# Turning part of the Mamba drives through TensorE, and the attention rows and mask of a fused Mamba and window-attention kernel

**Profile.** The page is one execution under the profiler, slowest core; times in us unless marked ns, Lnnn a source line. Parts: engine busy times, 40 slices in busy tenths (PEclk is TensorE's granted clock), DMA queues, the critical chain, the costliest instruction groups (busy, mean ns, idle before and its releaser), DMA issues.

```text
span 3921.5 us, 110568 instructions
## 1 busy us (share of the span) xinstructions
PE 3707.5 (95%) x43392; PEld 2518.5 (64%) x43392; DVE 3319.6 (85%) x3407; ACT 2915.4 (74%) x6890; POOL 3241.5 (83%) x2370
## 2 busy tenths in 40 slices
PE   7889989988789999999999999999999999999997
PEld 2333333333377777777777777777767777777775
DVE  4999999999688888888888887888878888788885
ACT  7555445553388887888888887888878888888885
POOL 3888888888698888888888888888888888888883
PEclk8999998998899999999999999999999999999999
DMA  1221222212100000000000000000000000000001
GB/s 68 73 76 70 76 71 75 76 71 83 50 16 2 16 3 2 17 2 16 3 6 13 2 16 2 6 13 3 16 2 6 13 2 16 2 6 2 2 3 44
DMA packets 31567, 102.12 MB, mean 26 GB/s; under 512 B 4676, under 2 KB 6600, under 8 KB 30928
## 3 DMA queue, kind: packets, MB, share of 16 engines
q1 hardware_dynamic: 31056, 95.05, 7.0%
HBM read 90.32 MB, written 4.72 MB: 24 GB/s over the span
## 4 chain that ended last, share of the span: by engine, by line
PE 68%; issue 2%; ACT 2%; DVE 0%; POOL 0%; POOLq 0%; ACTq 0%; DVEq 0%
PE ps L1116 17%; PE ps L1043 13%; PE ps L1105 9%; PE ps L1054 8%; PE ps L1093 7%; PE ps L1141 5%; PE ps L1154 3%; PE ps L1078 2%; PE ps L1065 1%; PE ps L1123 1%; PE ps L1129 1%; ACT prob L1246 0%; PE ps L1023 0%; ACT mixed L1255 0%; ACT w_qk L1175 0%
## 5 line engine op out<-in xcount | busy, mean ns | idle before, releaser
L1521 POOL TENSOR_TENSOR resid<-resid,sq 128x1024 f32<-128x1024 f32 x384 | 910.8, 2377 | 3.4 <-DVE sq L1376 2.9
L626 POOL TENSOR_TENSOR read<-state,c_row 128x1024 f32<-128x1024 f32 x256 | 719.8, 2831 | 153.9 <-DVE state L588 84.9
L1543 POOL TENSOR_TENSOR resid<-resid,rnorm 128x1024 f32<-128x1024 f32 x384 | 725.0, 1904 | 18.1 <-POOL rnorm L1535 0.4
L1116 PE MATMUL ps<-mixed,w_vo 128*128 128x128 f32 x6144 | 720.7, 276 | 3.0 <-ACT mixed L1255 2.8
L1116 PEld LDWEIGHTS ps<-mixed,w_vo 128*128 128x128 f32 x6144 | 711.5, 193 | 12.9 <-issue 4.6
L1043 PE MATMUL ps<-w_qk,xs_parts 128*128 128x512 f32 x2304 | 634.6, 411 | 35.4 <-issue 18.1
L1246 ACT ACTIVATE prob<-ps,stat 128x64 f32<-128x64 f32 x3072 | 653.5, 385 | 0.7 <-DVE stat L1396 0.5
L1376 DVE TENSOR_TENSOR sq<-ps,rope_l 128x1024 f32<-128x1024 f32 x384 | 462.4, 1204 | 101.5 <-ACT sq L1208 101.2
L393 PE MATMUL mamba_ps<-read,ident 128*128 128x512 f32 x1024 | 509.6, 638 | 15.4 <-POOL read L626 15.4
L1389 DVE TENSOR_TENSOR resid<-ps,rope_l 128x1024 f32<-128x1024 f32 x384 | 464.3, 1209 | 66.9 <-ACT sq L1208 59.7
L1043 PEld LDWEIGHTS ps<-w_qk,xs_parts 128*128 128x128 f32 x2304 | 412.4, 191 | 148.6 <-issue 73.8
(11 more groups left out here) (138 smaller groups left out, 5676.8 us busy)
## 6 DMA issues: line engine op xcount, KB each, us to landing
c_row<-c_rows SPq DMA_DIRECT2D x128, 512.0 KB, 3.6
w_stage<-w_qk_hbm SPq DMA_DIRECT2D x12, 512.0 KB, 4.7
vo_stage<-w_v_hbm SPq DMA_DIRECT2D x6, 512.0 KB, 3.7
vo_stage<-w_o_hbm SPq DMA_DIRECT2D x6, 512.0 KB, 4.6
xn<-x_hbm SPq DMA_DIRECT2D x4, 512.0 KB, 6.6
kept<-resid SPq DMA_DIRECT2D x8, 256.0 KB, 4.4
resid<-kept SPq DMA_DIRECT2D x8, 256.0 KB, 4.0
out_hbm<-resid SPq DMA_DIRECT2D x8, 256.0 KB, 2.0
```

Of the source, the lines that this page charges most:

```text
L626: pool.tensor_tensor(read[:, h, g % 2, :], state[:, h, g % 2, :], c_row[:, g % C_AHEAD, :], ALU.mult).then_inc(done[f"rd{h}"], 1)
L1116: last = pe.matmul(bank[:, 0:P], w_vo[:, l % 2, head_at(place_h), :], mixed[:, odd, place_h, :], start=place_h == 0, stop=place_h == HEADS ...
L1521: pool.tensor_tensor(qk[:, tile % 2, cols], qk[:, tile % 2, cols], sq[:, 1 + part, :], ALU.add).then_inc(done[f"rotated{part}"], 1)
L1543: pool.tensor_tensor(heads, heads, norms, ALU.mult).then_inc(done[f"normed{part}"], 1)
```

**Old kernel.**

| | us |
|---|---|
| median of 3 runs | 3920.66 (3914.4 to 3925.08) |
| span of the profiled execution | 3921.5 |
| TensorE (PE) busy | 3707.5 (95%) |
| VectorE (DVE) busy | 3319.6 (85%) |
| GpSimd (POOL) busy | 3241.5 (83%) |
| ScalarE (ACT) busy | 2915.4 (74%) |

**Reference program.**

```python
# Mamba, per sequence and direction: 256 inner channels (d), 16 states (n)
dt = softplus(dt @ W_dt.T + b_dt);  A = -exp(A_log)
def step(h, inp):
    dt_t, u_t, B_t, C_t = inp
    h = h * exp(dt_t[:, :, None] * A) + (dt_t * u_t)[:, :, None] * B_t[:, None, :]   # decay, drive
    y = einsum('bdn,bn->bd', h, C_t)
    return h, y
...
# attention, 16 heads of 64, windows of 32 tokens that see themselves and the window before
mask = (it < jb) | (it > jb + w) | (jb == -1)
sim = where(mask, -max, einsum('bhwie,bhwje->bhwij', bq, bk2) * QK_SCALE)
out = einsum('bhwij,bhwje->bhwie', softmax(sim, -1), bv2)
...
for i in range(6):
    x = attn_layer(shift_tokens(x), ...) + x
    x = ffn_layer(shift_tokens(x), ...) + x
```

**Patch.** In the Mamba part, states 2, 5, 8, 11 and 14 get their drive in another way. Once for each sequence TensorE turns dt*x and B so that tokens lie on partitions; for each such state ScalarE scales the turned dt*x by the column of B (8 instructions of 128x256), TensorE turns the product back into PSUM (8 transposes for each half), and the scan reads it there. VectorE has no multiplication for these states, and TensorE spreads no row for them. The stage lists of the Mamba part are new, and so is the choice of PSUM banks.

In the layers, TensorE turns the rows of a tile once and not a second time shifted by 32 tokens; the shifted rows come by two DMA transfers from the turned ones. The two mask products of 33x128 weights become eight of 33x32. Some semaphores are merged, and the program is built with a smaller DMA scratch.

```diff
-DRIVE_IN_PSUM = (4, 9, 10, 11, 14, 15,)
+DRIVE_IN_PSUM = (4, 10, 15)
+DRIVE_TURNED = (2, 5, 8, 11, 14)
+DRIVE_SPREAD = tuple(n for n in range(D_STATE) if n not in DRIVE_TURNED)
+TURNS_BY_STATE = 4
...
     for name, k in pe:
         other = 1 - pair
-        if name == "b":
-            pair = k % 2
-            take("b", k, [2 * pair, 2 * pair + 1], ("sc1", k))
-            if k % D_STATE in DRIVE_IN_PSUM:
-                take("dr0", k, [2 - 2 * pair, 3 - 2 * pair], ("sc0", k))
+        if name in ("b", "p0", "p1"):
+            pair = other
+            take(name, k, [2 * pair, 2 * pair + 1], (("sc1" if name == "b" else f"sc{name[1]}", k),))
+            if name == "b" and k % D_STATE in DRIVE_IN_PSUM:
+                take("dr0", k, [2 - 2 * pair, 3 - 2 * pair], (("sc0", k),))
...
+        dtx_t = sb("dtx_t", [P, SEQ // P, D_INNER])
+        drive_t = sb("drive_t", [P, SEQ // P, D_INNER])
+        b_t = sb("b_t", [P, 2, SEQ // P, D_STATE])
...
         def drive_of(h, g):
 
+            if g % D_STATE in DRIVE_TURNED:
+                first = SLOTS[f"p{h}", g][0]
+                return ps[:, first:first + 2, :]
             if h:
...
+                def turn_dtx(q):
+                    def stage(s):
+                        after(pe, ("tx0", s), ("tx1", s))
+                        to = free(f"tt{q}", s)
+                        for j in range(2):
+                            for h in range(HALVES):
+                                first = (2 * q + j) * P
+                                last = pe.transpose(to[:, (2 * j + h) * P:(2 * j + h + 1) * P], dtx[:, s % 2, h, first:first + P],
+                                                    ident[:, :])
+                        last.then_inc(done[f"tt{q}"], 1)
+                    return stage
+
+                def turn_b(s):
+                    after(pe, ("abc0", s), ("abc1", s))
+                    to = free("tb", s)
+                    for j in range(SEQ // P):
+                        last = pe.transpose(to[:, j * D_STATE:(j + 1) * D_STATE], x_dbl[0:D_STATE, j * P:(j + 1) * P],
+                                            ident[0:D_STATE, 0:D_STATE])
+                    last.then_inc(done["tb"], 1)
+
+                def turn_drive(h):
+                    def stage(g):
+                        after(pe, ("td", g))
+                        free(f"p{h}", g)
+                        to = drive_of(h, g).rearrange("p c n -> p (c n)")
+                        for j in range(SEQ // P):
+                            last = pe.transpose(to[:, j * P:(j + 1) * P], drive_t[:, j, h * P:(h + 1) * P], ident[:, :])
+                        last.then_inc(done[f"p{h}"], 1)
+                    return stage
...
+                def take_turned(q):
+                    def stage(s):
+                        after(act, (f"tt{q}", s), ("td", D_STATE * (s - 1) + LAST_TURNED))
+                        act.copy(dtx_t[:, 2 * q:2 * q + 2, :], bank(f"tt{q}", s).rearrange("p (j n) -> p j n", j=2)
+                                 ).then_inc(done[f"at{q}"], 1)
+                    return stage
+
+                def take_b(s):
+                    after(act, ("tb", s), ("td", D_STATE * (s - 2) + LAST_TURNED))
+                    act.copy(b_t[:, s % 2, :, :], bank("tb", s)[:, 0:SEQ // P * D_STATE].rearrange("p (j n) -> p j n", n=D_STATE)
+                             ).then_inc(done["ab"], 1)
+
+                def drive_turned(g):
+                    s, n = divmod(g, D_STATE)
+                    k = DRIVE_TURNED.index(n)
+                    before = D_STATE * s + DRIVE_TURNED[k - 1] if k else D_STATE * (s - 1) + LAST_TURNED
+                    after(act, *[(f"at{q}", s) for q in range(TURNS_BY_STATE)], ("ab", s), ("p0", before), ("p1", before))
+                    for j in range(SEQ // P):
+                        last = act.activation(drive_t[:, j, :], dtx_t[:, j, :], ACT.Identity, scale=b_t[:, s % 2, j, n:n + 1])
+                    last.then_inc(done["td"], 1)
...
-                        after(dve, (f"dec{h}", g), (f"dr{h}", g), (f"rd{h}", g - 2))
+                        after(dve, (f"dec{h}", g), (f"p{h}" if g % D_STATE in DRIVE_TURNED else f"dr{h}", g), (f"rd{h}", g - 2))
...
-    rows = sb("rows", [P, 2, 2, P])
+    rows = sb("rows", [P, 2, P])
+    rows_back = sb("rows_back", [P, 2, P])
...
+    def shifted_back(eng, tile):
+
+        eng.wait_ge(rows_shifted[tile % 2], 32 * (tile // 2 + 1))
...
+            def shift_rows(tile):
+                l, t, odd = place(tile)
+                after(sp, ("copy_rows", tile))
+                if tile >= 2:
+                    after(sp, ("mix", tile - 2))
+                before = (tile - 1 if t % SEQ_TILES else tile) % 2
+                sp.dma_start(rows_back[WINDOW:P, odd], rows[0:P - WINDOW, odd]).then_inc(rows_shifted[odd], 16)
+                sp.dma_start(rows_back[0:WINDOW, odd], rows[P - WINDOW:P, before]).then_inc(rows_shifted[odd], 16)
...
-                first = column(t * P)
-                for back in (WINDOW, 0):
-                    to = bank[:, 0:P] if back else bank[:, P:2 * P]
-                    last = pe.transpose(to, xa[:, first - back:first - back + P], ident[:, :])
-                last.then_inc(done["row_turn"], 1)
+                pe.transpose(bank[:, 0:P], shifted(xa, t * P, P), ident[:, :]).then_inc(done["row_turn"], 1)
...
                     rows_h = slice(64 * h, 64 * h + WINDOW + 1)
-                    pe.matmul(ps[:, S + h, :], sight_rows[rows_h, int(t % SEQ_TILES == 0), :], sight_hidden[rows_h, :],
-                              start=True, stop=False, skip_group_check=True)
+                    for w in range(WINDOWS):
+                        queries = slice(w * WINDOW, (w + 1) * WINDOW)
+                        pe.matmul(ps[queries, S + h, :], sight_rows[rows_h, int(t % SEQ_TILES == 0), queries], sight_hidden[rows_h, :],
+                                  start=True, stop=False, skip_group_check=True)
...
+                shifted_back(pe, tile)
                 banks = [turn_free("mix", tile, w) for w in range(WINDOWS)]
-                for own in range(2):
+                for own, of in enumerate((rows_back, rows)):
                     for w in range(WINDOWS):
                         rows_w = slice(w * WINDOW, (w + 1) * WINDOW)
-                        last = pe.matmul(banks[w], rows[rows_w, tile % 2, own, :], prob_t[rows_w, tile % 2, :, own, :],
+                        last = pe.matmul(banks[w], of[rows_w, tile % 2, :], prob_t[rows_w, tile % 2, :, own, :],
                                          start=own == 0, stop=own == 1)
...
-                act.copy(rows[:, tile % 2, :, :], turn_bank("row_turn", tile)[:, 0:2 * P].rearrange(
-                    "p (b n) -> p b n", b=2)).then_inc(done["copy_rows"], 1)
+                    shifted_back(act, tile - 1)
+                act.copy(rows[:, tile % 2, :], turn_bank("row_turn", tile)[:, 0:P]).then_inc(done["copy_rows"], 1)
...
-    nc = bacc.Bacc("TRN2", target_bir_lowering=False, num_devices=1)
+    nc = bacc.Bacc("TRN2", target_bir_lowering=False, num_devices=1, dynamic_dma_scratch_size=1024)
```

More of the change, by code:

```diff
@@ L33 @@
 MAMBA_PE = [
[9 rows of a table removed]
-MAMBA_ACT = [
[10 rows of a table removed]
-MAMBA_DVE = [
[10 rows of a table removed]
-MAMBA_POOL = [
[6 rows of a table removed]
-MAMBA_SP = [
-    (1, 2, "cd"), (1, 3, "cd"), (1, 4, "cd"), (1, 5, "cd"), (1, 6, "cd"), (1, 7, "cd"), (1, 8, "cd"), (1, 9, "cd"),
-    (1, 10, "cd"), (1, 11, "cd"), (1, 12, "cd"), (1, 13, "cd"), (0, None, "cst"), (1, 14, "cd"), (1, 15, "cd"),
-    (0, 0, "cd"), (0, 1, "cd")]
-DRIVE_IN_PSUM = (4, 9, 10, 11, 14, 15,)
[12 rows of a table added]
+MAMBA_ACT = [
[12 rows of a table added]
+MAMBA_DVE = [
[10 rows of a table added]
+MAMBA_POOL = [
[6 rows of a table added]
+MAMBA_SP = [
[3 rows of a table added]
+DRIVE_IN_PSUM = (4, 10, 15)
+DRIVE_TURNED = (2, 5, 8, 11, 14)
+DRIVE_SPREAD = tuple(n for n in range(D_STATE) if n not in DRIVE_TURNED)
+TURNS_BY_STATE = 4
 FRONT_PE = [
-    (0, "nm", 0), (0, "nm", 1), (0, "nv", 0), (0, "nv", 1), (0, "nm", 2), (0, "nm", 3), (0, "nv", 2), (0, "nm", 4),
-    (1, "nv", 3), (2, "nm", 5), (2, "nv", 4), (4, "nm", 6), (4, "nv", 5), (10, "nm", 7), (10, "nv", 6), (13, "nv", 7)]
+    (0, "nm", 0), (0, "nm", 1), (0, "nv", 0), (0, "nv", 1), (0, "nm", 2), (0, "nv", 2), (0, "nm", 5), (0, "nm", 4),
+    (0, "nv", 5), (0, "nv", 4), (0, "nm", 3), (0, "nv", 3), (0, "nm", 6), (0, "nm", 7), (0, "nv", 6), (0, "nv", 7)]
 FRONT_ACT = [
[8 rows of a table removed]
[7 rows of a table added]
+    (24, "naf", 5), (25, "naf", 6), (25, "naf", 2), (26, "naf", 7), (45, "naf", 3)]
 FRONT_DVE = [
[4 rows of a table removed]
[4 rows of a table added]
 FRONT_POOL = [
-    (0, "nr", 0), (0, "nr", 1), (0, "nr", 2), (0, "nr", 3), (0, "nr", 4), (0, "nr", 5), (2, "nr", 6), (4, "nr", 7)]
+    (0, "nr", 0), (0, "nr", 1), (0, "nr", 2), (0, "nr", 4), (0, "nr", 3), (0, "nr", 7), (0, "nr", 5), (0, "nr", 6)]
```

(101 more changed lines are left out.)

**Estimate beforehand.** The prediction took VectorE to bound the Mamba part, with TensorE close behind and becoming the limit after the change, and TensorE to bound the layers. 3921 - 45 (Mamba) - 25 (layers) = 3850 us, range 3795 to 3905.

**After the run.** New time over old: 0.998, so close to no change.

| | before | after |
|---|---|---|
| median of 18 runs, us | 3924.05 (3914.22 to 3928.45) | 3914.8 (3907.07 to 3926.47) |
| ratio after / before | | 0.998, 95% interval 0.9972 to 0.9988 |
| span of the profiled execution, us | 3921.5 | 3921.5 |
| TensorE / VectorE / ScalarE / GpSimd busy, us | 3707.5 / 3319.6 / 2915.4 / 3241.5 | 3716.7 / 3307.3 / 3035.4 / 3178.6 |

The kernel is about 9 us faster, where 71 us were forecast. The two profiled executions have equal spans, since the one after was a little slower than its median and the one before a little faster; so the traces tell where time moved, and the medians tell how much is left.

The account below looks back on a forecast made before the run.

Parts of the forecast that it names:

- nearly all on the path: Layers: dropping one transpose of two in each of 192 tiles saves 25 us, nearly all of it shortening the kernel.
- VectorE is relieved of 96 us: Mamba part: 5 of 16 states lose both drives, 80 instructions of about 1.2 us, leaving VectorE about 845 us.
- One transpose of two saves 0.13 us per tile, 25 us: Layers, row transposes: a pair takes 0.27 us, so dropping one in each of 192 tiles saves 25 us in all.
- The eight narrow mask products overlap, so no change: Layers, mask: eight narrow products overlap as the score products do, so the mask stays at 0.39 us.
- The shifted rows, now by transfers, land well before the mix: Layers: the transferred shifted rows should arrive well before the mix, which waits for the softmax; no time was added.
- TensorE nets 70 us of work there, becomes the limit and gets a higher clock: Mamba part: some 100 us of transposes come, 30 us of row products go; TensorE near 990 us, granted clock above 0.92.
- The Mamba part gets 45 us shorter, half of what VectorE saves: Mamba part, up to about 1060 us: expected 45 us shorter, with ScalarE's extra 140 us hidden.
- The way to a slower kernel that was named: Mamba part: TensorE keeps gaps and low clock, 1140 us there, 80 more; kernel near 3975 us; chance of slower 0.08.

**Why the prediction was wrong.**

The prediction was 3850 us: 45 us less in the Mamba part, 25 us less in the layers. Measured were 3914.8 against 3924.05 us, 9 us less. In the two profiled executions the Mamba part ended 12.5 us sooner, and the rest took 12.4 us longer (2923.8 against 2911.4 us). Two steps failed.

**The layers, "nearly all on the path".** The main cause here is that the change takes work from TensorE, but the time comes back as stops where one block of 256 fetched instructions ends and the next has not come. These idle times are 34 us after and 4 us before; without the difference the layers would be some 18 us shorter, by an estimate from these two numbers and the 12.4 us. Where the blocks are cut in the layers depends on every instruction ahead of them, and the new Mamba part has 1601 TensorE instructions more. With the old layers behind the new Mamba part the kernel took 3943.5 us, and with 48 useless small products put between them, which restore the old place of the cuts, 3914.9 us. In the kernel before, 32 such products ahead of the layers cost 42 us (3965.2 against 3923.3 us). The new layers stop as much from either of two places tried (34 and 35 us), and at 3914.8 and 3917.2 us they are no faster than the old ones cut well; no run has the new layers without these stops. The prediction summed durations and had no term for the supply of instructions. In the score burst 256 instructions go in 1.3 us at the fastest, and at the stops the transfer of a block began 2.2 to 2.9 us before TensorE went on, so a cut in a bad place stops it. The Trainium skill, page "Runtime: NRT & Kernel Launch", section "Instruction fetch mechanics", says that instructions come in blocks of 16 KiB, 256 instructions, and that crossing a boundary is mostly hidden. The blocks agree with the trace (352 transfers for 90,265 records before); "mostly hidden" holds for the kernel before (4 us) and for the old layers put back to its place (6 us), and not for the others (18 to 35 us).

**The Mamba part, "VectorE is relieved of 96 us", of which half was to show.** The main cause here is that scans which read both inputs from SBUF now wait for GpSimd: of the 94 us that the drives gave back, 79 were lost again. TensorE, with more work, is a second limit beside it.

Point by point:

- *One transpose of two saves 0.13 us per tile, 25 us.* Near in size for the stage itself: from the start of the row transposes to the next stage TensorE took 42.1 us before and 21.6 us after. But the transposes of the heads around them took 386.0 us instead of 373.5, so 12 of these 20 us came back there; why is not shown.
- *The eight narrow mask products overlap, so no change.* Their overlap was right, and better than forecast: from the start of the mask to the first score 61.8 us before and 43.5 us after. But they put 12 more instructions ahead of the 256 of the scores, so the burst is longer. With two mask products again, and all else as changed, the idle time ahead of the scores was 24 us instead of 32, and the kernel took 3918.75 us, 4 us more: the mask alone is nearly even. That run also shifts where the blocks are cut, so what the longer burst costs by itself is not shown.
- *The shifted rows, now by transfers, land well before the mix.* Held: TensorE took 380 us from the start of the mix to the next stage, against 376 us before.
- *VectorE is relieved of 96 us in the Mamba part.* This is the step that failed there. The drives did fall by 94 us, but 79 us came back: 64 scans with both inputs in SBUF rose from 2.27 to 3.33 us in mean, and 8 subtractions from 1.2 to 2.6 us, because they wait for a GpSimd instruction under way. In all 46 scans that took over 2.4 us one was under way at the start, and the scan was longer by what that had left to run, less 0.12 us. With GpSimd's read-out product replaced by a memset, which reads nothing, scans and subtractions were 2.39 and 1.2 us and the kernel took 3874.5 us; 32 scans beside a memset took 2.29 us at most, and the seven beside a product that was left took 3.3 us. How much of these 40 us is owed to the scans, and how much to the shorter read-out, is not shown. Before, such scans hardly waited (79 of 80 took under 2.3 us, the longest 2.43) and GpSimd's products were the ones held up (2.83 us in mean, against 2.54 after). That the scans of turned states, which follow one another without a multiplication between, let GpSimd always have work under way is my reading of the timelines; no run isolates it. The Trainium skill, page "SBUF — State Buffer", section "SBUF: two separate sides", says that VectorE operations with two SBUF inputs and GpSimd share a port pair as an exclusive lock when the GpSimd instruction reads SBUF, and that whoever starts first keeps it for the whole instruction. The trace agrees: the scans lengthen by up to 2.2 us (4.47 us the longest), about one GpSimd product of 2.36 us, and beside the memset they do not.
- *TensorE nets 70 us of work there, becomes the limit and gets a higher clock.* The work came as forecast (109 us for the new transposes, 32 us less for the rows of B); its busy time rose by only 39 us, with the granted clock up from 0.92 to 0.95. With about half of its additions into y left out, the kernel took 3883.4 us, 31 us less. So TensorE is indeed a limit, but one of two: between 400 and 600 us it is busy 195 us and VectorE 194.
- *The Mamba part gets 45 us shorter, half of what VectorE saves.* The step rested on the 96 us; net VectorE saved 15. The part's last scan ended 12.5 us sooner. The first scan began 10.5 us later (VectorE waited 16.7 us for a spread row of B at the start); the stretch between them shrank by 23 us.
- The way to a slower kernel that was named, TensorE keeping its gaps and a low clock in the Mamba part, did not come; the clock rose.

**What to carry to other kernels.**

Where TensorE issues bursts of a few hundred tiny instructions, look in the trace for waits on "issue" that recur at the same count modulo 256. A change anywhere earlier in the program can move them by tens of microseconds, so compare variants with the place restored, or at several places (with a few useless instructions put in), before judging either. Before moving work from VectorE, count its instructions with two SBUF inputs beside a busy GpSimd: their price depends on who comes first.

**What the runs showed of the hardware.**

- TensorE stopped at places 193 and 194 of its record count modulo 256 for up to 2.3 us at a time; identical layers took 2911 to 2955 us from the last scan to the end, by the place of their first instruction.
- A VectorE scan with both inputs in SBUF that began while a GpSimd product was under way took longer by what the product had left to run, less 0.12 us (all 46 scans of over 2.4 us in the changed kernel, up to 4.47 us instead of 2.27); one with an input in PSUM never took over 2.29 us, nor did one beside a GpSimd memset.
- Small fp32 products of 64x32 weights stand in the trace as two passes, each with its weight load: four instructions.
- Eight bf16 mask products of 33x32 weights took less time to the first score (0.23 us a tile) than two of 33x128 (0.32 us).
- The granted clock in the first 1060 us fell from 0.95 to 0.87 when TensorE's busy time there fell from 959 to 855 us.
